# Chunk scores of a gated linear-attention layer: one fp32 product replaced by three fp32r passes, with the decay rows' exponential read from DRAM

## The diff under test

The scores are three passes: keys and queries are each split into a high part rounded to fp32r (ScalarE, `keys_hi` for each unit of four chunks, `q_hi` for each chunk) and the remainder (VectorE, `keys_t_lo`, `q_lo`). The rotated keys are summed into `kr` itself, and there is one key buffer pair instead of two `kT` buffers. The prologue writes a second DRAM tensor, the exponential of the decay rows, and a second broadcast DMA for each chunk brings it beside the decay row. ScalarE's `exp_cum` in each step is gone. The mask and the decay matrix are worked in place in the row's buffer, so the mask no longer waits for the previous chunk's decayed scores, and the row's DMA does.

```diff
+        exp_dram = nc.dram_tensor("decay_exps", (BATCH * 2 * P, C), F32, kind="Internal").ap()
...
-        gb = sb("gb", 2 * 512)
-        dec = sb("dec", 512)
-        eg = sb("eg", 512)
+        gb = sb("gb", 4 * 512)
...
-        kT = [sb(f"kT{i}", UNIT) for i in range(2)]
+        kTh = sb("kTh", UNIT, F32R)
+        kTl = sb("kTl", UNIT, F32R)
+        qh = sb("qh", 512, F32R)
+        ql = sb("ql", 512, F32R)
...
             def decay_rows(c, T, row):
 
-                if c > 0:
-                    sp.wait_ge(a_eg, after(T + c - 2))
-                    sp.wait_ge(g_mask, after(T + c - 2))
-                sp.dma_start(gb[:, (c % 2) * 512:(c % 2 + 1) * 512],
-                             cum_rows[bass.ds(row, 1), :].to_broadcast([P, R * C])).then_inc(gb_in[c % 2], 16)
+                if c > 1:
+                    sp.wait_ge(v_sf, after(T + c - 2))
+                    sp.wait_ge(g_qe, after(T + c - 2))
+                sp.dma_start(decay_row(c), cum_rows[bass.ds(row, 1), :].to_broadcast([P, R * C])
+                             ).then_inc(gb_in[c % 2], 16)
+                sp.dma_start(exp_row(c), exp_rows[bass.ds(row, 1), :].to_broadcast([P, R * C])
+                             ).then_inc(gb_in[c % 2], 16)
...
             def scores(t, s, u):
                 if s % CU == 0:
-                    pe.wait_ge(g_k, after(u)); pe.wait_ge(g_q, after(t + CU - 1))
-                pe.wait_ge(v_dl, after(t - 1))
-                mm(heads(pS[:, :]), chunk(kT, s), chunk_of(q_v, s), True, True).then_inc(pe_s, 1)
+                    pe.wait_ge(a_kTh, after(u)); pe.wait_ge(v_kTl, after(u))
+                pe.wait_ge(a_qh, after(t)); pe.wait_ge(v_ql, after(t)); pe.wait_ge(v_dl, after(t - 1))
+                k_ = slice(s % CU * C, (s % CU + 1) * C)
+                mm3(pS[:, :], kTh[:, k_], kTl[:, k_], qh[:, :], ql[:, :], True, True).then_inc(pe_s, 1)
...
-            def exp_cum(c, par, T):
-
-                act.wait_ge(gb_in[par % 2], 8 * T + 16 * (par // 2 + 1))
-                act.wait_ge(g_qe, after(c - 1))
-                f(eg[:, :], gb[:, (par % 2) * 512:(par % 2 + 1) * 512], ACT.Exp).then_inc(a_eg, 1)
-
...
+            def q_hi(c, s):
+                act.wait_ge(pe_s, after(c - 1))
+                if s % CU == 0:
+                    act.wait_ge(g_q, after(c + CU - 1))
+                f(heads(qh[:, :]), chunk_of(q_v, s), ACT.Copy).then_inc(a_qh, 1)
+
+            def keys_hi(u, t):
+                act.wait_ge(g_k, after(u)); act.wait_ge(pe_s, after(t))
+                f(kTh[:, :], kr[:, :], ACT.Copy).then_inc(a_kTh, 1)
...
-                    if nxt:
-                        exp_cum(t + 1, s + 1, T)
...
+                    if ahead and h == 3:
+                        keys_hi(un, t)
+                    if nxt and h < CU - 1:
+                        q_hi(t + 1, s + 1)
...
                     y_square(t)
+                    if nxt and h == CU - 1:
+                        q_hi(t + 1, (s + 1) % CH)
...
+            def q_lo(c, s):
+                dve.wait_ge(a_qh, after(c))
+                tt(heads(ql[:, :]), chunk_of(q_v, s), heads(qh[:, :]).bitcast(F32), ALU.subtract).then_inc(v_ql, 1)
+
+            def keys_t_lo(u):
+                dve.wait_ge(a_kTh, after(u))
+                minus(kTl[:, :], kr[:, :], kTh[:, :]).then_inc(v_kTl, 1)
...
                     if s < KEPT:
                         weighted_lo(K + s)
+                    if look and h == 3:
+                        keys_t_lo(U + s // CU + 1)
+                    if not (last and s == CH - 1) and h < CU - 1:
+                        q_lo(t + 1, s + 1)
...
                     minus(sl[:, :], pZ[:, :], sh[:, :]).then_inc(v_y2l, 1)
+                    if not (last and s == CH - 1) and h == CU - 1:
+                        q_lo(t + 1, (s + 1) % CH)
...
-                pool.wait_ge(gb_in[par % 2], 8 * T + 16 * (par // 2 + 1))
-                pool.wait_ge(v_sf, after(c - 1))
+                pool.wait_ge(gb_in[par % 2], 16 * T + 32 * (par // 2 + 1))
                 pool.sem_inc(passed, 1)
                 nc.gpsimd.affine_select(
-                    out=dec[:, :], in_=gb[:, (par % 2) * 512:(par % 2 + 1) * 512], compare_op=ALU.is_ge,
+                    out=decay_row(par), in_=decay_row(par), compare_op=ALU.is_ge,
...
-                tt(kT[usb][:, :], kr[:, :], vT[:, :], ALU.add).then_inc(g_k, 1)
+                tt(kr[:, :], kr[:, :], vT[:, :], ALU.add).then_inc(g_k, 1)
```

More of the change, by code:

```diff
@@ L97, in build @@
         cum_rows = cum_dram.rearrange("(r h) t -> r (h t)", h=R)
+        exp_rows = exp_dram.rearrange("(r h) t -> r (h t)", h=R)
         xh = sb("xh", KT * SEQ, F32R)
@@ L178, in chunk, with decay_row, exp_row @@
             return t[s // CU][:, (s % CU) * C:(s % CU + 1) * C]
+        def decay_row(c):
+            return part(gb, c % 2 * 2)
+        def exp_row(c):
+            return part(gb, c % 2 * 2 + 1)
         def heads(t):
@@ L195, in build @@
         lb = q32[:, 0:NT * 512].rearrange("p (t o) -> p t o", t=NT)
-        mix = [t[:, :].rearrange("p (t m) -> p t m", t=NT) for t in (eg, qe)]
+        mix = [t[:, :].rearrange("p (t m) -> p t m", t=NT) for t in (part(gb, 2), qe)]
         bsh = [kr[RANK + b * 2 * RANK:2 * RANK + b * 2 * RANK, :] for b in range(BATCH)]
@@ L234, in build @@
             sem("pe_" + n) for n in pe_names]
-        act_names = ("w_hi", "expg", "decay", "ysq", "ysq_hi", "vT", "v32", "kn", "ln_ss", "rms", "y_hi",
-                     "exp_gate", "ln_gate", "sigm", "vs_hi", "s_hi")
-        (a_wh, a_eg, a_dec, a_y2, a_y2h, a_vT, a_v, a_kn, a_ln, a_r, a_yh, a_e, a_u, a_sg, a_vsh, a_dh) = act_sems = [
+        act_names = ("w_hi", "decay", "ysq", "ysq_hi", "vT", "v32", "kn", "ln_ss", "rms", "y_hi",
+                     "exp_gate", "ln_gate", "sigm", "vs_hi", "s_hi", "q_hi", "kT_hi")
+        (a_wh, a_dec, a_y2, a_y2h, a_vT, a_v, a_kn, a_ln, a_r, a_yh, a_e, a_u, a_sg, a_vsh, a_dh, a_qh, a_kTh) = act_sems = [
             sem("act_" + n) for n in act_names]
         dve_names = ("scal", "negg", "s_decayed", "weighted", "rope", "w_lo", "acc", "krope", "state",
-                     "ysq_lo", "ygated", "gclamp", "vs_lo", "kn_lo", "s_lo", "v_lo")
-        (v_scal, v_neg, v_sf, v_vs, v_rope, w_lo_done, v_acc, v_kr, v_st, v_y2l, v_yg, v_gc, v_vsl, v_knl, v_dl, v_vl) = dve_sems = [
+                     "ysq_lo", "ygated", "gclamp", "vs_lo", "kn_lo", "s_lo", "v_lo", "q_lo", "kT_lo")
+        (v_scal, v_neg, v_sf, v_vs, v_rope, w_lo_done, v_acc, v_kr, v_st, v_y2l, v_yg, v_gc, v_vsl, v_knl, v_dl, v_vl, v_ql, v_kTl) = dve_sems = [
             sem("dve_" + n) for n in dve_names]
@@ L288, in build @@
         GL_OUT = TILES // 2 * 16
-        gl_pre = [gcb, dec]
+        gl_pre = [gcb, part(gb, 3)]
         gl_sig = [sg, yw]
@@ L450, in _ @@
             sp.wait_ge(p0["rows_sb"], 1)
-            sp.dma_start(cum_dram.rearrange("(n p) t -> p n t", p=P), eg[:, :].rearrange("p (n t) -> p n t", t=C)
-                         ).then_inc(cum_out, 16)
-            sp.wait_ge(cum_out, 16)
+            for dst, src in ((cum_dram, part(gb, 2)), (exp_dram, qe[:, :])):
+                sp.dma_start(dst.rearrange("(n p) t -> p n t", p=P), src.rearrange("p (n t) -> p n t", t=C)
+                             ).then_inc(cum_out, 16)
+            sp.wait_ge(cum_out, 32)
             sp.sem_inc(passed, 1)
@@ L534, in keys_transpose @@
                     cols = slice(i * C, (i + 1) * C)
-                    last = nc.tensor.transpose(pK[:, cols], kT[usb][:, cols], ident)
+                    last = nc.tensor.transpose(pK[:, cols], kr[:, cols], ident)
                 last.then_inc(pe_kt, 1)
@@ L795, in w_hi @@
                 w_hi_at(N + m, slot, 16 * (FIRST_USES[slot] + G * PER_GROUP[slot] + nth + 1), k)
-            def exp_cum(c, par, T):
-                act.wait_ge(gb_in[par % 2], 8 * T + 16 * (par // 2 + 1))
-                act.wait_ge(g_qe, after(c - 1))
-                f(eg[:, :], gb[:, (par % 2) * 512:(par % 2 + 1) * 512], ACT.Exp).then_inc(a_eg, 1)
             def decay(c, cc):
                 act.wait_ge(g_mask, after(c))
+                dec = decay_row(cc)
                 for h in range(R):
@@ L1011, in _ @@
             act.wait_ge(p0["abs"], 1)
-            f(eg[:, :], soft[1], ACT.Exp, scale=-1.0).then_inc(p0["u"], 1)
+            f(part(gb, 2), soft[1], ACT.Exp, scale=-1.0).then_inc(p0["u"], 1)
             f(expA, expA, ACT.Exp).then_inc(p0["exp_a"], 1)
@@ L1026, in _ @@
             act.wait_ge(p0["last"], 1)
-            f(eg[:, :], pS[:, :], ACT.Copy).then_inc(p0["rows_sb"], 1)
+            f(part(gb, 2), pS[:, :], ACT.Copy)
+            f(qe[:, :], pS[:, :], ACT.Exp).then_inc(p0["rows_sb"], 1)
             f(cd_all, pY[:, :], ACT.Exp).then_inc(p0["chunk_decay"], 1)
@@ L1034, in _ @@
             values_t(0)
-            act.wait_ge(cum_out, 16)
-            exp_cum(0, 0, 0)
             act.wait_ge(v_neg, after(0))
@@ L1040, in _ @@
             decay(0, 0)
+            keys_hi(0, -1)
             gate_sigmoid(3)
```

(15 more changed lines are left out.)

## The computation

```
xn = layernorm(x)                                  # x: (2, 1024, 512)
q, k = rope(xn @ Wq.T), rope(xn @ Wk.T);  v = xn @ Wv.T
dt = softplus(xn @ Win.T + dt_bias);  G = cumsum(dt * -exp(A_log_bias))   # in each chunk
scores = einsum('bhnid,bhnjd->bhnij', qc, kc)
decay  = where(i >= j, exp(G[i] - G[j]), 0)
y_intra = einsum('bhnij,bhnjd->bhnid', scores * decay, v * dt)
y_inter = einsum('bhnid,bhnde->bhnie', qc * exp(G), state)   # the state runs over the chunks
y = rmsnorm(y_intra + y_inter) * gnorm_w * silu(xn @ Wg.T)
s = y @ Wo.T
g = silu(xn @ kernel + bias + two low-rank terms)
out = x + s * g
```

## Where the time went without the edit

| | before |
|---|---|
| time, median of 3 runs | 1870.38 us (1867.6 to 1870.92) |
| profiled execution, own time | 1869.88 us |
| its span | 1868.0 us |
| busy, PE / PEld | 1812.8 us (97%) / 1449.7 us (78%) |
| busy, DVE / ACT / POOL | 1296.1 us (69%) / 1236.7 us (66%) / 1322.8 us (71%) |
| mean granted TensorE clock | 0.993 |

### One profiled run, no edit

The page is one execution under the profiler, slowest core; times in us unless marked ns, Lnnn a source line. Parts: engine busy times, 40 slices in busy tenths (PEclk is TensorE's granted clock), DMA queues, the critical chain, the costliest instruction groups (busy, mean ns, idle before and its releaser), DMA issues. The chain is left out here.

```text
span 1868.0 us, 29193 instructions
## 1 busy us (share of the span) xinstructions
PE 1812.8 (97%) x8264; PEld 1449.7 (78%) x8264; DVE 1296.1 (69%) x2515; ACT 1236.7 (66%) x2396; POOL 1322.8 (71%) x1072
## 2 busy tenths in 40 slices
PE   5998999999999999999999999999999999999995
PEld 4776888878787878888787788878888887878774
DVE  5575677767766776767677767776667676766674
ACT  4565766677666767676666666766676767666663
POOL 2345767777776767777788877777776777767674
PEclk9999999999999999999999999999999999999998
DMA  7322212121111112121343211121121212111112
GB/s 232 113 91 69 62 46 63 43 71 39 62 56 51 59 48 63 33 79 39 131 141 101 79 57 57 41 66 52 51 67 40 67 30 82 39 62 56 51 62 85
DMA packets 69596, 127.69 MB, mean 68 GB/s; under 512 B 7504, under 2 KB 8096, under 8 KB 69536
## 3 DMA queue, kind: packets, MB, share of 16 engines
q1 hardware_dynamic: 68880, 125.33, 21.2%
q0 software_dynamic: 656, 1.64, 0.3%
HBM read 114.10 MB, written 12.85 MB: 68 GB/s over the span
## 5 line engine op out<-in xcount | busy, mean ns | idle before, releaser
L482 PE MATMUL pO<-wh,yq 128*128 128x512 f32 (+1 forms) x1032 | 347.7, 397 | 5.6 <-POOL yq L1418 5.6
L1418 POOL TENSOR_TENSOR yq<-yw,yq 128x512 fp32r<-128x512 f32 x128 | 208.9, 1632 | 152.0 <-ACT yq L780 147.8
L1413 POOL TENSOR_TENSOR yw<-yw,s 128x512 f32<-128x512 f32 x128 | 164.9, 1288 | 187.2 <-ACT yw L780 187.1
L1428 POOL TENSOR_TENSOR wl<-raw,wh 128x512 fp32r<-128x512 f32 x214 | 272.9, 1299 | 0.0
L1071 DVE SCALAR_TENSOR_TENSOR pS<-pS,scal,dec 128x128 f32<-128x128 f32 x512 | 144.9, 352 | 166.9 <-PE pS L482 135.5
L482 PE MATMUL pQ<-xh,wh 128*128 128x512 f32 x512 | 249.9, 488 | 0.0
L482 PEld LDWEIGHTS pO<-wh,yq 128*128 128x128 f32 (+1 forms) x1032 | 194.9, 189 | 52.0 <-issue 6.0
L482 PE MATMUL pG<-xh,wh 128*128 128x512 f32 x512 | 212.2, 415 | 0.0
L482 PE MATMUL pO<-wl,yq 128*128 128x512 f32 x512 | 203.1, 397 | 0.0
L482 PE MATMUL pG<-xh,wl 128*128 128x512 f32 x512 | 202.5, 396 | 0.0
L482 PE MATMUL pG<-xl,wh 128*128 128x512 f32 x512 | 200.8, 392 | 0.0
(11 more groups left out here) (201 smaller groups left out, 4458.4 us busy)
## 6 DMA issues: line engine op xcount, KB each, us to landing
raw<-wstream SPq DMA_DIRECT2D x224, 256.0 KB, 2.9
gb<-decay_rows SPq DMA_DIRECT2D x128, 256.0 KB, 3.2
acc<-x SPq DMA_DIRECT2D x16, 256.0 KB, 8.4
fg<-gate_layer SPq DMA_DIRECT2D x16, 256.0 KB, 3.3
fx<-x SPq DMA_DIRECT2D x16, 256.0 KB, 3.4
out<-fg SPq DMA_DIRECT2D x16, 256.0 KB, 2.1
x_hi<-xh SPq DMA_DIRECT2D x2, 1024.0 KB, 4.9
x_lo<-xl SPq DMA_DIRECT2D x2, 1024.0 KB, 7.4
```

The source lines that it names most:

```text
L482: return nc.tensor.matmul(o, l, r, start=start, stop=stop)
L1413: tt(heads(yw[:, :]), heads(yw[:, :]), chunk_of(s_v, s), ALU.mult).then_inc(g_t, 1)
L1418: tt(yl[:, :], yw[:, :], yh[:, :].bitcast(F32), ALU.subtract).then_inc(g_yl, 1)
L1428: tt(slab(wl, k), part(raw, slot), slab(wh, k).bitcast(F32), ALU.subtract).then_inc(w_lo_done, 1)
```

## A guess before measuring

The prediction took TensorE to bound the kernel where the change acts: 1870.4 us, less 24 us for cheaper scores, plus 1 us, gives about 1847 us, range 1841 to 1860 us.

## On the chip

Slower: a run takes 1.8% more time than it did.

| | before | after |
|---|---|---|
| time | 1869.84 us, median of 4 | 1903.51 us, median of 4 (1899.72 to 1905.36) |
| ratio | | 1.0178, 95% interval 1.0165 to 1.0191 |
| span of the profiled execution | 1868.0 us | 1900.8 us |
| DVE busy | 1296.1 us | 1462.1 us |
| ACT / POOL busy | 1236.7 / 1322.8 us | 1247.4 / 1384.5 us |

The kernel is 33.7 us slower, where 23 us faster was forecast.

The account below looks back on a forecast made before the run.

Parts of the forecast that it names:

- TensorE bounds the kernel: Between 150 and 1780 us TensorE is busy 1626.85 of 1630 us, so less TensorE issue shortens the span.
- The saving, 0.18 to 0.19 us a step: Scores on TensorE: fp32 costs 0.87 us, three fp32r passes 0.69; over 128 steps 23 to 24 us saved.
- VectorE's idle time holds the new work, and no full step stalls: VectorE's subtraction, 1.0 to 1.3 us a step plus a quarter for keys, fits 3.7 us idle; no full-step stall.
- 1.4 us of slack for the low part of the decayed scores: It ends at 951.38, TensorE wants it at 952.79; the new subtractions sit behind it in the step's order.
- ScalarE's work is nearly even: ScalarE trades the row's exponential for the queries' copy, nearly even, plus one more copy for each four steps.
- The second broadcast fits: The added second broadcast DMA fits a 20% DMA share.
- The last four steps and the prologue, 1 to 3 us together: Last four steps, where TensorE waits for others, and prologue, with second write and first splits, may lose 1 to 3 us.
- The rival that I named: Added VectorE work, slowed by GpSimd's SBUF use, delays the attention product 0.25 us a step: 32 us, 1878 us; slower 0.06.

Follow-up runs that it names:

- the reordered kernel: Kernel after, with the queries' subtraction behind the gate clamp at unit boundaries and SyncE's loads first in each batch's last group: 1875.81 us, ratio 1.0024.
- the runs with a changed order: Kernel after with boundary subtraction behind clamp, 1878.62 us; plus loads first, 1875.81; that with one fp32 score pass, 1888.88, or subtraction also late at batch ends, 1868.22.
- the kernel with everything reordered: Kernel after, subtraction behind the clamp at unit boundaries and wherever VectorE multiplies output tiles, SyncE's loads first in batches' last groups: 1868.22 us, ratio 0.9987.

## Looking back

### Why the prediction was wrong

In this part a group is eight steps, counted from 0 to 15 over both batches, and s is a chunk's number in its group. The steps s = 0 and s = 4 begin a unit of four chunks; groups 7 and 15 are the last of their batches.

**The cause.** The main cause of the 33.7 us loss is the place of one new VectorE instruction, the subtraction that makes the low part of the queries. It takes 1.2 us and was put ahead of the clamp of the gate projection at unit boundaries, and in the other steps ahead of the input of the sum of squares (in the last group of a batch ahead of an output tile's multiplication too). VectorE, ScalarE and GpSimd each work in order, so clamp, sigmoids, norm functions and gated product moved by about 1 us, and behind the gated product stands the low part of the decayed scores, for which TensorE waits. With only the boundary subtraction moved behind the clamp the kernel took 1878.6 us in place of 1903.5. With it moved in the batch-end steps too, and the loads at the batch's end issued first, it took 1868.2 us, just under the 1871.5 us of before on the same chip. Of the 23 us that were forecast, 3.3 us came. In the trace of that kernel the 13 ordinary groups together are 10.6 us shorter than before, groups 7 and 8 are 1.1 us longer, group 15 is 5.2 us longer, and the first scores start 2.2 us later.

**TensorE bounds the kernel: right before the change, not after.** Between 150 and 1780 us TensorE was busy for 1626.85 of 1630 us. That said nothing of how near the other engines were to making it wait. In the kernel after it is busy 1598.89 us of the same stretch.

**The saving, 0.18 to 0.19 us a step: right in size, wrong in count.** Steps in which TensorE stays full became 0.15 to 0.19 us shorter. With one fp32 product of the high parts put back (low parts left out of the product) in the reordered kernel, these steps grew by the same. I multiplied by all 128 steps; the s = 0 step of each group gives nothing, since the other engines set its length, and swapping three passes for one fp32 pass cost only 13.1 us in all. The Trainium skill, page "FP8 and Floating Point Precision", section "TensorE Precision Notes", says that true FP32 takes 4 passes through the array. The trace is close to that: 0.87 us for the fp32 scores are 3.8 passes of 0.23 us.

**VectorE's idle time holds the new work, and no full step stalls: the step that failed.** The 3.7 us of mean idle time a step were there (the sum divided by 128, though only about 121 steps lie in the stretch, so it is 3.9 us), and VectorE's busy time grew by 166 us without filling up (77%). The subtraction took 1.17 us in the mean, inside the 1.0 to 1.3 us that I gave it. But I took an average where the order counts. I asked when the subtraction's own reader (the next scores) needs it, and that was met: TensorE waited for it once, 0.9 us, in the first step. I did not ask what stands behind it in VectorE's queue. Behind it stood the clamp, and TensorE's waits for the low part of the decayed scores grew from 14.4 to 38.9 us.

**1.4 us of slack for the low part of the decayed scores: read in the wrong kind of step.** That was a step at the end of a unit. In the s = 0 step of the kernel before, the low part ended at 1125.12 and TensorE wanted it at 1125.29: 0.17 us. The delay of 0.9 us broke through there, 15 times. At s = 4 the low part ended 0.75 us ahead before. In the kernel after it ended 0.80 us later against the scores, while the cheaper scores let TensorE come for it 0.18 us sooner, and those steps became 0.46 us longer than they would be with the saving alone.

**ScalarE's work is nearly even: right.** ScalarE's busy time rose by only 11 us. Its copy of the queries now comes before the sigmoids at the boundary: with the subtraction moved away, the first sigmoid function still starts 0.32 us later against the scores (2.05 in place of 2.37 us ahead). But the low part of the decayed scores then ends 4.85 us after the scores' start, against 4.82 us before, so this delay hardly reaches it. The s = 0 steps that stay 0.32 us longer than before have another cause: the same VectorE subtraction, inside these steps ahead of the input of the sum of squares. In groups 7 and 15, where one run moved it behind, the s = 0 step was at +0.01 and -0.02 us.

**The second broadcast fits: right on traffic, wrong on waits.** With it cut to one partition (the queries' decay then left stale) the kernel still took 1900.6 us. The busy share of the DMA engines between 150 and 1780 us rose from 0.20 to 0.26. But giving up the separate mask buffer moved the row's DMA behind the decayed scores, and with it all loads in SyncE's queue. At the first batch's end a weight slab came late, and one step lost 4.35 us. With the loads issued first this step's loss was gone and the kernel took 1896.6 us.

**The last four steps and the prologue, 1 to 3 us together: too low.** The last four steps lost 8.4 us and the prologue 0.75 us. In these steps TensorE waits for the low part of the decayed scores in any case; at s = 4 of group 15 this wait grew from 3.3 to 6.3 us. The rest goes together with a lower granted clock. Over group 15 it was 0.93 before and 0.87 after. In the runs with a changed order the group lost 1.8 us at a mean clock of 0.95, 3.2 us at 0.92, 5.2 us at 0.89 and 7.3 us at 0.88. Whether the waits lowered the clock or the clock lengthened the waits was not tested apart, so the size of this loss stays open.

**The rival that I named had the right path, but not the size or the place.** It said that the added VectorE work makes the attention product wait for the scores' chain by 0.25 us in each of 128 steps, which gives 1878 us. That is 25 us below the measured 1903.5 us. The scores' chain was late, but not in each step: 15 boundaries lose 1.2 us and some steps at the batch ends 2.5 to 4.5 us, while most steps gain. A chance of 0.06 for slower was too low for a change that put 1.3 us a step into an in-order queue whose boundary step had not been read.

### What to carry to other kernels

When TensorE is full and the other engines look idle for a quarter of the time, look for the step with the least slack, not the typical one: in every kind of step, subtract the end of the last input from the start of the matmul that needs it. Then place new work behind the instructions that feed that path; an instruction that nobody waits for still delays all that stands behind it in its engine's queue. The same holds for a DMA queue: a wait that is harmless for its own transfer delays every load issued behind it.

### What the runs showed of the hardware

The subtraction of two SBUF tiles has no fixed cost. In the kernel after, its durations were (min, median, max ns):

```profile
L1107 DVE TENSOR_TENSOR ql<-q,qh x128: 682/1250/1555, 164.4 to 1867.5; 128x512 fp32r<-128x512 f32 x128
```

The subtraction for `decl`, with one PSUM input, stayed at 677 to 693 ns. GpSimd's product for the decayed queries rose in turn from a mean of 1325 to 1607 ns. At the boundary behind the clamp, in the kernel with everything reordered, the subtraction took 0.68 us (start 1115.92), in a stretch in which GpSimd had nothing to do but the last 0.07 us of a product. The Trainium skill, "GPSIMD Engine Reference", section "Specifications", says that GpSimd shares its SBUF interfaces with VectorE and contends with VectorE instructions that have two SBUF inputs. The trace agrees with that. The delay can also fall on GpSimd: in the kernel after, the keys' subtraction, with two SBUF inputs, kept its 0.69 us, and GpSimd's sum for the queries that began behind it took 1.64 us, against 1.29 us at the same place before.

```profile
1135.16 0.69 DVE L1085 TENSOR_TENSOR kTl<-kr,kTh 128x512 fp32r<-128x512 f32 x1
...
1135.37 1.64 POOL L1441 TENSOR_TENSOR q<-tq,tr 128x512 f32<-128x512 f32 x1 [0.59 <-DVE tr L1139]
```

So part of the gain from moving the subtraction is that it became shorter there (mean over all steps 1171 ns after, 1014 ns with everything reordered); how much of the gain is place and how much is length was not tested apart. An estimate from the two durations: of the 0.9 us that each boundary gained, up to 0.54 us (1.22 less 0.68) would have come from the shorter subtraction at its old place, where its 0.68 us would still have been more than the 0.17 us of slack.

Waits and a lower clock also came together. Around the end of TensorE's wait of 2.85 us in group 7, the granted clock fell to the lower of its two levels (1.2 in place of 2.4 GHz) for part of the next stretch, and passes then started 0.42 us apart:

```profile
934.10 0.76 PE L496 MATMUL pY<-dech,vh 128*128 128x512 f32 x1 [2.85 <-DVE decl L1085]
...
934.67 0.63 PE L496 MATMUL pY<-decl,vh 128*128 128x512 f32 x1
...
935.09 0.63 PE L496 MATMUL pY<-dech,vl 128*128 128x512 f32 x1
```

The busy time by stretch (PE, PEld, DVE, ACT, POOL, clock, DMA share, GB/s) has the mean granted clock there and over group 7 with the first step of group 8:

```profile
934.00:938.00 4.00, 3.90 (x15) 3.52 (x16) 3.94 (x7) 2.71 (x7) 3.89 (x4) 0.60 0.45 173
...
911.00:1048.00 137.00, 125.90 (x557) 101.34 (x556) 107.13 (x183) 84.76 (x166) 106.91 (x81) 0.96 0.44 144
```

From 0.96 an estimate is (1 - 0.96) x 137 = about 5.5 us of the 16.5 us that groups 7 and 8 lost; before, the clock over the same steps (903 to 1027 us) was 1.00. It is an upper bound, since a low clock costs nothing while TensorE waits. The last group, before and then after:

```profile
1758.00:1868.00 110.00, 87.49 (x370) 67.85 (x368) 68.68 (x135) 58.92 (x115) 68.15 (x54) 0.93 0.21 70
```

```profile
1781.00:1900.80 119.80, 92.55 (x379) 74.12 (x377) 78.09 (x145) 60.27 (x118) 69.07 (x54) 0.87 0.28 88
```
